# One ring of three PSUM banks for the max pass and the tasks of a Trainium2 transformer block

## The chip, the cores and the metric

The kernel runs on one core of a Trainium2 chip. The metric is the device time of one launch in microseconds (us). Work is spread over TensorE (PE in the profile, its weight loads PEld), VectorE (DVE), ScalarE (ACT), GpSimd (POOL) and SyncE (SP), which issues the DMAs. Each engine runs its own queue in order; engines wait for each other on semaphores. PSUM, where TensorE writes its results, has eight banks of 128 partitions by 512 f32 values.

## The reference

One transformer block, on 8 batches of 1024 rows by 256 columns, in f32:

```python
mod = (silu(c) @ wmod).reshape(8, 6, 1, 256)
sa, ca, ga, sb, cb, gb = (mod[:, i] for i in range(6))   # ga, gb: sign kept, |.| at least 0.25
h = layernorm(x) * (1 + ca) + sa
Q = ((h @ W_dq) @ W_uq).reshape(8, 1024, 16, 16)
ckv = h @ W_dkv
K, V = (ckv @ W_uk).reshape(...), (ckv @ W_uv).reshape(...)
s = where(causal, Q·K / 4, -inf)                          # per batch and head, 1024 x 1024
x = x + ga * (softmax(s) @ V).reshape(8, 1024, 256) @ W_o
h = layernorm(x) * (1 + cb) + sb
x = x + gb * ((h @ W1[b].T + b1[b]) @ W2[b].T + b2[b])    # W1[b] 1024 x 256, W2[b] 256 x 1024
```

## The kernel before

The kernel is a pipeline over the 8 batches. While batch b is in attention, the same loop does the first half of batch b+1 ("pre": layernorm, projections) and the second half of batch b-1 ("post": output projection, second layernorm, the two linear layers merged into one matrix w12). A prologue does the "pre" of batch 0 and an epilogue the "post" of batch 7. The first batch has no "post" and the last has no "pre"; the six between them, batches 1 to 6, are alike.

A batch is 48 slots: 4 groups of 4 heads, and per group 12 steps (qh, kb), one for each half of the query rows and each block of 128 keys at or below the diagonal. In a slot, TensorE does in this order (`iteration`, L1033): the scores of heads 0 and 1 (`score_tile`), one max tile (m0), the scores of heads 2 and 3, one max tile (m1), the weighted values of the slot before (`weigh`, L1029, into the bank `u`), the max tiles up to three in all (m2; four where the slot has six or more, `before_tasks`, L173), the slot's task, and the remaining max tiles. ScalarE takes the exponentials out of the score banks `st` (L633). VectorE and ScalarE go through the same slots, each in its own queue.

**The max pass.** The softmax needs the largest score of each row before the exponential. So every score is computed twice: in the max pass, query rows lie on the partitions, and TensorE multiplies a tile of up to 128 x 512 scores in bf16 (`max_tile`, L996), which VectorE reduces along its columns: a diagonal tile head by head with the mask added (L735, up to four instructions a tile), any other tile in one instruction (L739). A group has 38 max tiles (`NMAX`). They are computed three slots ahead of the group that needs them (`LEAD`), spread over 12 slots by a planner (`maxima_of`, L164) which weighs TensorE's columns in a slot against VectorE's other work there; "tile (g, n)" is tile n of group g. The tiles go through two banks of PSUM, `sm[:, n % 2]`: tile n waits until VectorE has taken tile n-2 (L993).

**The tasks.** All other matmuls of a batch, 41 tasks in a full batch, one in each of 41 slots, stand in a table of slots: v (slots 0, 43, 44, 46), w12 (1, 2), bias (4), max_t (9, 21, 33, 45), ln1_t (10, 11, 13, 14), attn_out (12, 17, 23, 24), down (15, 16), up (18, 19, 20, 22 and 26 to 29), ln2_t (30, 31, 32, 34), ffn (35 to 38) and w2_t (39 to 42). Inside the batches every task writes the one scratch bank `sc` and waits until the task before it has been taken, by ScalarE or by VectorE (max_t, w12, bias, attn_out, ffn). All of them count in one semaphore, `scratch_taken`; the same count says that a task's producer is done (`PRODUCER`, L131). In the prologue and the epilogue, where no scores are in flight, tasks go round five banks, `sc` and the four of `st` (L289). The eight banks of PSUM are `st` 4, `sm` 2, `u` 1, `sc` 1.

**The row maxima.** After a group's last max tile, the task max_t transposes the 128 x 32 maxima into its bank. VectorE's `max_rows` (L748) then splits the negated values into three bf16 parts: a TENSOR_SCALAR from PSUM (L754), a SCALAR_TENSOR_TENSOR that writes what is left to `mrow_r` in SBUF (L756), a CAST of `mrow_r` (L759) and a subtraction from `mrow_r` (L761). SyncE moves the parts by DMA into three extra rows of `qs` (L397); TensorE waits for that (`m_loaded`) at the first slot of the group.

**What else stands in these queues.** VectorE does the layernorm of batch b+1 in slots 2 to 10: statistics, moments, and two normalising instructions each in slots 7, 8, 9 and 10 (`normalised`, L721; from SBUF to SBUF). It does the statistics of the second layernorm in the attn_out slots. GpSimd multiplies the attention output of batch b-1 by the inverse sums in two instructions (`normalise`, L530), works out rstd (L524, in two places of a batch), splits the projected q and k into bf16 parts (L313 to L316) and adds the bias rows (L538).

## Time and profile before

| | |
|---|---|
| time, median of 3 runs | 1509.59 us (1506.3 to 1510.71) |
| profiled execution, its own time | 1506.01 us |
| its span in the trace | 1504.3 us |
| mean granted TensorE clock | 0.957 |
| PE busy | 1315.6 us (87%), 8744 matmuls |
| PEld busy | 647.2 us (43%) |
| DVE busy | 1117.8 us (74%), 3284 instructions |
| ACT busy | 772.9 us (51%) |
| POOL busy | 332.1 us (22%) |

The span runs from the first to the last instruction in the trace; the execution's own time is 1.7 us more. Busy is the time in which an engine has an instruction running; the shares are of the span. Matmuls overlap in TensorE's pipeline, so their recorded lengths can add up to more than its busy time. The granted clock is what the throttle let TensorE have, 1.00 being 2.4 GHz. The loop of batch 0 starts at 100.8 us in the trace, batch 3 at 602.48 and batch 4 at 776.40.

### The profile page before, as it was taken

The page shows a single profiled execution, that of the slowest core. Times are in us where ns is not written, and L with a number is a line of the kernel's source. Part 1 is how long each engine was busy: PE and PEld are TensorE (multiplying, and loading weights), DVE is VectorE, ACT ScalarE, POOL GpSimd, SP SyncE. Part 2 cuts the span into 40 slices and gives each one's busy share as a digit, 9 for nine tenths or more (in the row PEclk, how much of TensorE's full clock was granted, in tenths as well). Part 3 has the DMA queues.
Part 4 walks back from the last instruction along what each step waited for, and adds up shares of the span by engine and source line. Part 5 has one row for each costly group of instructions (what it writes and reads, how often), then busy time and mean ns, then how long its engine had stood idle before and what let it go on. Part 6 is the DMA issues. An engine that isn't in the chain of part 4 may idle for free.

```text
span 1504.3 us, 24761 instructions
## 1 busy us (share of the span) xinstructions
PE 1315.6 (87%) x8744; PEld 647.2 (43%) x8744; DVE 1117.8 (74%) x3284; ACT 772.9 (51%) x1106; POOL 332.1 (22%) x291
## 2 busy tenths in 40 slices
PE   2579989898998999989998999989998999989965
PEld 2224334444553445444544445544454445534434
DVE  5588767878778787778777787778878687768513
ACT  1216656465545565546564565445654565555630
POOL 5300330116001350015301260013501062010103
PEclk9769989999999999999999999999999999999987
DMA  2770286506762175604864086511865057520141
GB/s 86 135 147 30 62 151 120 111 11 128 152 143 59 44 156 118 137 29 90 149 144 101 1 148 167 112 55 55 148 144 107 29 110 145 114 87 11 36 117 38
DMA packets 99468, 147.73 MB, mean 98 GB/s; under 512 B 17608, under 2 KB 53896, under 8 KB 99344
## 3 DMA queue, kind: packets, MB, share of 16 engines
q1 hardware_dynamic: 99344, 146.15, 45.5%
q8 instruction: 69, 1.13, 0.3%
q14 instruction: 55, 0.45, 0.1%
HBM read 102.31 MB, written 34.62 MB: 91 GB/s over the span
## 4 chain that ended last, share of the span: by engine, by line
PE 62%; DVE 26%; issue 5%; DMA 3%; POOL 1%; SPq 1%; ACT 1%; DVEq 0%; ACTq 0%; POOLq 0%
PE sm L996 15%; PE u L1029 13%; PE st L1013 11%; DVE sm L735 8%; DVE mx L739 5%; DVE xn L721 4%; PE sc L963 3%; PE sc L978 3%; PE sc L983 3%; PE sc L942 2%; PE st L1011 2%; PE sc L935 2%; DVE mx L735 2%; PE sc L939 2%; PE sc L946 2%
## 5 line engine op out<-in xcount | busy, mean ns | idle before, releaser
L633 ACT ACTIVATE prob<-st 128x1024 f32<-128x1024 f32 (+3 forms) x768 | 590.4, 813 | 431.6 <-PE st L1013 428.1
L735 DVE CUSTOM_DVE_ANT_0 sm<-sm,mask_qk 128x128 f32<-128x128 f32 (+3 forms) x1024 | 484.0, 511 | 145.1 <-PE sm L996 138.9
L996 PE MATMUL sm<-ks,qs 96*128 96x512 bf16 (+3 forms) x1536 | 457.7, 339 | 118.4 <-DVE mx L735 78.3
L1013 PE MATMUL st<-qs,ks 99*128 99x512 bf16 (+3 forms) x1536 | 414.9, 332 | 0.6 <-ACT prob L633 0.5
L739 DVE TENSOR_REDUCE mx<-sm 128x1 f32<-128x512 f32 x512 | 336.2, 686 | 55.0 <-PE sm L996 53.3
L1029 PE MATMUL u<-prob,vs 128*32 128x512 f32 (+3 forms) x3072 | 329.2, 502 | 3.0 <-ACT us L621 2.7
L996 PEld LDWEIGHTS sm<-ks,qs 96*128 96x128 bf16 x1536 | 138.4, 98 | 411.3 <-DVE mx L735 220.5
L1011 PE MATMUL st<-mask_kq,ident_b 128*128 128x128 bf16 x1024 | 209.3, 224 | 7.7 <-DMA qs<-mrow 7.7
L1013 PEld LDWEIGHTS st<-qs,ks 99*128 99x128 bf16 x1536 | 151.4, 100 | 119.7 <-issue 21.5
L524 POOL TENSOR_TENSOR rstd<-var,half 128x8 f32<-128x8 f32 x16 | 26.3, 1643 | 656.2 <-DVE var L715 656.2
L735 DVE DVE_READ_ACCUMULATOR2_ANT mx<- 128x1 f32 x1024 | 142.6, 139 | 0.0
L313 POOL TENSOR_TENSOR up_r<-up_f,parts 128x512 f32<-128x512 f32 x60 | 69.5, 1159 | 307.0 <-ACT parts L604 303.9
L1011 PEld LDWEIGHTS st<-mask_kq,ident_b 128*128 128x128 bf16 x1024 | 101.9, 100 | 49.8 <-ACT prob L633 12.7
L1029 PEld LDWEIGHTS u<-prob,vs 128*32 128x32 f32 x3072 | 62.0, 108 | 110.5 <-issue 92.3
L581 ACT ACTIVATE hT<-sc,mod_b 128x512 f32<-128x512 f32 x58 | 45.1, 778 | 84.4 <-PE sc L935 84.4
L841 DVE TENSOR_TENSOR w<-sc,w 128x512 f32<-128x512 f32 x57 | 39.4, 692 | 62.4 <-PE sc L983 33.5
L530 POOL TENSOR_TENSOR uc<-uc,w 128x1024 f32<-128x1024 f32 x16 | 37.3, 2353 | 180.5 <-DMA w<-inv_scratch 180.5
L316 POOL TENSOR_TENSOR parts<-up_r,parts 128x512 bf16<-128x512 f32 x60 | 69.5, 1158 | 4.7
L603 ACT ACTIVATE up_f<-sc 128x512 f32<-128x512 f32 x57 | 34.0, 597 | 70.4 <-PE sc L942 68.8
L314 POOL TENSOR_TENSOR parts<-up_f,parts 128x512 bf16<-128x512 f32 x60 | 69.9, 1165 | 0.0
L978 PE MATMUL sc<-wo_g,uc 128*128 128x256 f32 x232 | 55.6, 383 | 0.0
L963 PE MATMUL sc<-w2T,w 128*128 128x256 f32 x240 | 54.4, 379 | 0.0
(124 smaller groups left out, 1038.7 us busy)
## 6 DMA issues: line engine op xcount, KB each, us to landing
parts_scratch<-parts SPq DMA_DIRECT2D x32, 768.0 KB, 7.4
qs<-parts_scratch SPq DMA_DIRECT2D x192, 128.0 KB, 4.7
ks<-parts_scratch SPq DMA_DIRECT2D x192, 128.0 KB, 7.4
w<-L_ffn_W_dram SPq DMA_DIRECT2D x16, 1024.0 KB, 5.3
xa<-L_attn_x_dram SPq DMA_DIRECT2D x8, 1024.0 KB, 5.7
uc<-us SPq DMA_DIRECT2D x128, 64.0 KB, 2.4
w<-L_attn_x_dram SPq DMA_DIRECT2D x8, 1024.0 KB, 5.7
w<-inv_scratch SPq DMA_DIRECT2D x16, 512.0 KB
```

What stands on the lines that cost most here:

```text
L313: ops.tensor_tensor(up_r[:], f, p[:, 0, :], ALU.subtract).then_inc(s["split_step"], 1)
L314: ops.tensor_tensor(p[:, 1, :], f, p[:, 0, :], ALU.subtract).then_inc(s["split_step"], 1)
L316: ops.tensor_tensor(p[:, 2, :], up_r[:], p[:, 1, :], ALU.subtract)\
L633: nc.scalar.activation(prob[:, n % 2, 2 * pair:2 * pair + 2, q0:NQ], st[:, pair, :, q0:NQ], ACT.Exp, scale=SCALE).then_inc(s["exped"], 1)
L735: last = nc.vector.tensor_tensor_reduce(out=scores, in0=scores, in1=mask_qk[:, NQ - w:NQ], scale=1.0, scalar=LOWEST, op0=ALU.add, op1=ALU. ...
L739: last = nc.vector.tensor_reduce(dst, sm[:, n % 2, 0:nh * w].rearrange("p (h k) -> p h k", h=nh), AX, ALU.max)
L963: last = mm(sc_[:, 0:D], w1[:, o, i * P:(i + 1) * P], w2T[:, o, :], start=(o == 0), stop=(o == KO - 1))
L978: last = mm(sc_[:, j * D:(j + 1) * D], uc[:, k, (2 * i + j) * P:(2 * i + j + 1) * P], wo_g[:, k, :], start=(k == 0), stop=(k == KD - 1))
L996: last = mm(sm[:, n % 2, j * w:(j + 1) * w], qs[0:ROWS, h, qb * P:(qb + 1) * P], ks[0:ROWS, h, k0:k0 + w], start=True, stop=True)
L1011: mm(st[:, pair, j, q0:q0 + P], ident_b[:], mask_kq[:], start=True, stop=False, skip_group_check=True)
L1013: last = mm(st[:, pair, j, q0:NQ], ks[:, h, kb * P:(kb + 1) * P], qs[:, h, qh * NQ + q0:(qh + 1) * NQ], start=not diagonal, stop=True, ski ...
L1029: last = mm(u[j * VC:(j + 1) * VC, q0:NQ], vs[:, kb, g * GH + j, :], prob[:, n % 2, j, q0:NQ], start=(kb == 0), stop=(kb == (qh + 1) * QB ...
```

## The change

`sc` goes, and `sm` has three banks (`RING`). The max tiles and the tasks of all eight batches are written down in one list in the order in which TensorE does them (`ring_order`). Each item of the list takes the next bank of the ring, and waits for the item three places before it to be taken (`leave_ring`): a max tile by VectorE (`max_taken`), a task by whoever takes it. The single count `scratch_taken` is split for this into `scalar_took` and `vector_took`; a task's wait for its producer becomes a wait of its own. The max tiles of the very first group keep `n % 2`. The prologue and the epilogue go round five banks as before, with `sm[:, 2]` in the place of `sc`.

`mrow_r` goes too: what is left of the row maxima lies in columns 128 to 255 of the PSUM bank from which it is worked out (`rest`). The bank is free for the next item after the fourth instruction of the split, where `sc` was free after the second; `m_split_step` counts four steps a group in place of three.

The order of the work on each engine, the planner and the table of tasks stay as they are. The core of the diff:

```diff
-        def __init__(self, base, tasks, banks=1):
-            self.base, self.tasks, self.banks = base, tasks, banks
+        def __init__(self, before, tasks):
+            self.tasks = tasks
             self.at = {task: i for i, task in enumerate(tasks)}
+            self.base, self.taken_before = before["all"], before
+            self.turn = {}
+            for task in tasks:
+                self.turn[task] = sum(taker(other) == taker(task) for other in self.turn) + 1
         def done(self, task):
             return self.base + self.at[task] + 1
-        def bank(self, task):
-            return self.at[task] % self.banks
+        def took(self, task):
+            return taker(task), self.taken_before[taker(task)] + self.turn[task]
+    def taker(task):
+        return {"max_t": "rows", "w12": "vector", "bias": "vector", "attn_out": "vector", "ffn": "vector"}.get(task[0], "scalar")
...
+    def parts_of_slot(slot, pre, post):
+        maxima = [m for m in maxima_of(slot) if m[0] < G or pre]
+        tasks = [(kind, task) for kind, task in slot_tasks[slot] if wanted(kind, pre, post)]
+        n = before_tasks(maxima)
+        return maxima[0:1], maxima[1:2], maxima[2:n], tasks, maxima[n:]
+    RING = 3
+    ring_order = [("max", 0, g, n) for g, n in EARLY]
+    for b in range(B):
+        for slot in range(NSL):
+            m0, m1, m2, tasks, m3 = parts_of_slot(slot, b < B - 1, b > 0)
+            ring_order += [("max", b, g, n) for g, n in m0 + m1 + m2] + [("task", b, task) for _, task in tasks]
+            ring_order += [("max", b, g, n) for g, n in m3]
+    ring_place = {item: i for i, item in enumerate(ring_order)}
+    phase_of = [first] + [steady(b) for b in range(1, B - 1)] + [last_phase]
...
-        mrow_r = sb("mrow_r", [GH * T, P])
...
-        sm = ps("sm", [P, 2, NQ])
+        sm = ps("sm", [P, RING, NQ])
         u = ps("u", [P, NQ])
-        sc = ps("sc", [P, NQ])
...
         def taken(phase, task):
-            return phase.done(task) + 1
-        scratch_banks = [sc[:]] + [st[:, i // 2, i % 2, :] for i in range(4)]
-        def scratch(phase, task):
-            return scratch_banks[phase.bank(task)]
+            who, count = phase.took(task)
+            return (s["m_split_step"], 4 * count) if who == "rows" else (s[who + "_took"], count)
+        side_banks = [sm[:, 2, :]] + [st[:, i // 2, i % 2, :] for i in range(4)]
+        def on_side(phase):
+            return phase is prologue or phase is epilogue
+        def scratch(phase, b, task):
+            if on_side(phase):
+                return side_banks[phase.at[task] % SIDE_BANKS]
+            return sm[:, ring_place["task", b, task] % RING, :]
+        def max_bank(b, g, n):
+            return sm[:, n % 2 if b == 0 and g == 0 else ring_place["max", b, g, n] % RING, :]
+        def leave_ring(eng, item):
+            place = ring_place[item]
+            if place >= RING:
+                before = ring_order[place - RING]
+                if before[0] == "max":
+                    eng.wait_ge(s["max_taken"], (before[1] * G + before[2]) * NMAX + before[3] + 1)
+                else:
+                    eng.wait_ge(*taken(phase_of[before[1]], before[2]))
+            else:
+                eng.wait_ge(s["max_taken"], NMAX)
+                eng.wait_ge(*taken(prologue, UPS[1][-1]))
...
-                sp.wait_ge(s["m_split_step"], b * G * 3 + g * 3 + 3)
+                sp.wait_ge(s["m_split_step"], (b * G + g) * 4 + 4)
...
+                bank = max_bank(b, g, n)
                 dst = (mx[:, g % 2, h0:h0 + nh, qb] if k0 == 0 else mx2[:, g % 2, h0:h0 + nh, qb - QB])
                 if diagonal:
                     for j in range(nh):
-                        scores = sm[:, n % 2, j * w:(j + 1) * w]
+                        scores = bank[:, j * w:(j + 1) * w]
...
-                base = b * G * 3 + g * 3
+                base = (b * G + g) * 4
                 dve.wait_ge(s["scratch_ready"], phase.done(("max_t", g)))
                 dve.wait_ge(s["m_loaded"], b * G * 48 + (g + 1) * 48)
-                m = scratch(phase, ("max_t", g))[0:GH * T, 0:P]
+                bank = scratch(phase, b, ("max_t", g))[0:GH * T, :]
+                m, rest = bank[:, 0:P], bank[:, P:2 * P]
                 nc.vector.tensor_scalar(mrow[:, g % 2, 0, :], m, -1.0, None, ALU.mult).then_inc(s["m_split_step"], 1)
                 dve.wait_ge(s["m_split_step"], base + 1)
-                nc.vector.scalar_tensor_tensor(out=mrow_r[:], in0=m, scalar=-1.0, in1=mrow[:, g % 2, 0, :],
-                                               op0=ALU.mult, op1=ALU.subtract).then_inc(s["scratch_taken"], 1)
-                dve.wait_ge(s["scratch_taken"], taken(phase, ("max_t", g)))
-                nc.vector.tensor_copy(mrow[:, g % 2, 1, :], mrow_r[:]).then_inc(s["m_split_step"], 1)
+                nc.vector.scalar_tensor_tensor(out=rest, in0=m, scalar=-1.0, in1=mrow[:, g % 2, 0, :],
+                                               op0=ALU.mult, op1=ALU.subtract).then_inc(s["m_split_step"], 1)
                 dve.wait_ge(s["m_split_step"], base + 2)
-                nc.vector.tensor_tensor(mrow[:, g % 2, 2, :], mrow_r[:], mrow[:, g % 2, 1, :], ALU.subtract)\
+                nc.vector.tensor_copy(mrow[:, g % 2, 1, :], rest).then_inc(s["m_split_step"], 1)
+                dve.wait_ge(s["m_split_step"], base + 3)
+                nc.vector.tensor_tensor(mrow[:, g % 2, 2, :], rest, mrow[:, g % 2, 1, :], ALU.subtract)\
                   .then_inc(s["m_split_step"], 1)
...
-            def task_in(phase, task, batch):
+            def task_in(phase, b, task, batch):
                 name, i = task[0], task[-1]
-                sc_ = scratch(phase, task)
-                if phase.banks > 1:
-                    at = phase.at[task]
-                    free = phase.base + 1 if at == 0 else phase.done(task) - (phase.banks - 1) if at >= phase.banks else 0
-                    ready = taken(phase, PRODUCER[task]) if task in PRODUCER else 0
-                    if max(free, ready) > 0:
-                        pe.wait_ge(s["scratch_taken"], max(free, ready))
-                else:
-                    pe.wait_ge(s["scratch_taken"], phase.done(task))
+                sc_ = scratch(phase, b, task)
+                if not on_side(phase):
+                    leave_ring(pe, ("task", b, task))
+                elif phase is epilogue and phase.at[task] == 0:
+                    pe.wait_ge(s["scalar_took"], to_epilogue["scalar"])
+                    pe.wait_ge(s["vector_took"], to_epilogue["vector"])
+                elif phase.at[task] >= SIDE_BANKS:
+                    pe.wait_ge(*taken(phase, phase.tasks[phase.at[task] - SIDE_BANKS]))
+                if task == V[-1]:
+                    pe.wait_ge(*taken(prologue if b == 0 else phase_of[b - 1], PRODUCER[task]))
+                elif task in PRODUCER:
+                    pe.wait_ge(*taken(phase, PRODUCER[task]))
+                if name == "w12" and i == 0:
+                    pe.wait_ge(*taken(phase_of[b - 1], W2_T[-1]))
+                if name == "ffn" and i == 0:
+                    pe.wait_ge(*taken(phase, W12[-1]))
...
-                pe.wait_ge(s["max_taken"], b * G * NMAX + g * NMAX + n + 1)
+                if b > 0 or g > 0:
+                    leave_ring(pe, ("max", b, g, n))
+                elif n > 1:
+                    pe.wait_ge(s["max_taken"], n - 1)
+                bank = max_bank(b, g, n)
                 for j in range(nh):
                     h = g % G * GH + h0 + j
-                    last = mm(sm[:, n % 2, j * w:(j + 1) * w], qs[0:ROWS, h, qb * P:(qb + 1) * P],
+                    last = mm(bank[:, j * w:(j + 1) * w], qs[0:ROWS, h, qb * P:(qb + 1) * P],
                               ks[0:ROWS, h, k0:k0 + w], start=True, stop=True)
```

## Rows read from the trace of the kernel before

**Rows 1.** Waits, whole run: engine, tile, line, releaser: us in total, times, longest.
```profile
PEld u L1029 <- issue: 92.3, 308, 0.9
...
PE sm L996 <- DVE mx L735: 78.3, 107, 4.5
...
PE sm L996 <- DVE mx L739: 24.5, 59, 0.6
```

**Rows 2.** Windows: batch 3 in stages (slots 0, 3, 11, 13, 18, 23, 31, 42).
```profile
core 0: us, PE busy (x) PEld busy (x) DVE busy (x) ACT busy (x) POOL busy (x), PEclk, DMA share, GB/s
602.48:619.70 17.22, 16.61 (x101) 10.43 (x98) 10.64 (x34) 5.92 (x8) 0.00 (x0) 1.00 0.92 165
619.70:640.63 20.93, 19.25 (x144) 7.62 (x143) 20.00 (x63) 13.46 (x17) 3.26 (x2) 1.00 0.37 105
640.63:653.58 12.95, 8.68 (x52) 4.90 (x50) 8.50 (x23) 4.75 (x7) 3.04 (x2) 0.74 0.24 83
653.58:672.49 18.91, 18.19 (x120) 8.86 (x118) 13.30 (x38) 10.15 (x15) 0.00 (x0) 1.00 0.01 2
672.49:691.15 18.66, 16.90 (x104) 6.45 (x103) 15.90 (x50) 11.47 (x16) 10.31 (x9) 1.00 0.01 2
691.15:720.99 29.84, 26.35 (x178) 12.83 (x177) 25.80 (x72) 17.67 (x28) 18.10 (x16) 1.00 0.79 146
720.99:757.45 36.46, 35.64 (x264) 19.58 (x263) 28.69 (x84) 20.77 (x30) 6.31 (x9) 1.00 0.81 157
757.45:776.40 18.95, 18.39 (x140) 8.90 (x138) 15.08 (x52) 12.09 (x18) 0.00 (x0) 1.00 0.34 103
sum 173.92, PE 160.01 PEld 79.56 DVE 137.91 ACT 96.28 POOL 41.02; mean PE 20.00 PEld 9.94 DVE 17.24 ACT 12.03 POOL 5.13
```

**Rows 3.** Timeline of TensorE in batch 3: max tiles that wait, and two that don't.
```profile
start us, us, engine line op out<-in xcount [idle before <-releaser]
...
604.38 0.39 PE L996 MATMUL sm<-ks,qs 96*128 96x512 bf16 x1 [0.19 <-DVE mx L735]
...
613.88 0.39 PE L996 MATMUL sm<-ks,qs 96*128 96x512 bf16 x1 [0.41 <-DVE mx L739]
...
619.27 0.60 PE L996 MATMUL sm<-ks,qs 96*128 96x512 bf16 x2
...
645.30 0.50 PE L996 MATMUL sm<-ks,qs 96*128 96x384 bf16 x1 [4.27 <-DVE mx L735]
...
690.12 0.34 PE L996 MATMUL sm<-ks,qs 96*128 96x384 bf16 x1 [1.25 <-DVE mx L735]
```

**Rows 4.** Timeline of VectorE and GpSimd in slots 9 to 11 of batch 3.
```profile
639.02 4.65 POOL L530 TENSOR_TENSOR uc<-uc,w 128x1024 f32<-128x1024 f32 x2 [5.66 <-DMA w<-inv_scratch]
639.15 0.28 DVE L756 SCALAR_TENSOR_TENSOR mrow_r<-sc,mrow 32x128 f32<-32x128 f32 x1
639.46 1.98 DVE L759 CAST mrow<-mrow_r 32x128 bf16<-32x128 f32 x1
641.48 2.33 DVE L761 TENSOR_TENSOR mrow<-mrow_r,mrow 32x128 bf16<-32x128 f32 x1
643.74 0.72 DVE L721 TENSOR_SCALAR xn<-xa,mean,rstd 128x256 f32<-128x256 f32 x2
```

**Rows 5.** By source line, whole run: count, shortest/median/longest ns, first and last start.
```profile
L759 DVE CAST mrow<-mrow_r x32: 214/214/2146, 95.0 to 1411.6; 32x128 bf16<-32x128 f32 x32
L761 DVE TENSOR_TENSOR mrow<-mrow_r,mrow x32: 278/280/2330, 95.2 to 1411.8; 32x128 bf16<-32x128 f32 x32
```

**Rows 6.** Timeline of three engines in slots 18 to 21 of batch 3.
```profile
674.72 0.55 DVE L735 CUSTOM_DVE_ANT_0 sm<-sm,mask_qk 128x384 f32<-128x384 f32 x1
...
675.63 1.02 PE L942 MATMUL sc<-cqT,wuq 128*128 128x512 f32 x2
...
677.27 0.59 ACT L604 ACTIVATE parts<-sc 128x512 bf16<-128x512 f32 x1
...
677.75 0.38 PE L996 MATMUL sm<-ks,qs 96*128 96x512 bf16 x1
...
688.11 1.16 DVE L761 TENSOR_TENSOR mrow<-mrow_r,mrow 32x128 bf16<-32x128 f32 x1
```

**Rows 7.** Timeline of VectorE in slot 9 of batch 1.
```profile
295.06 2.74 DVE L721 TENSOR_SCALAR xn<-xa,mean,rstd 128x256 f32<-128x256 f32 x2
```

More of the change, by code:

```diff
@@ L106, in build, with later @@
     class Phase:
-        def __init__(self, base, tasks, banks=1):
-            self.base, self.tasks, self.banks = base, tasks, banks
+        def __init__(self, before, tasks):
+            self.tasks = tasks
             self.at = {task: i for i, task in enumerate(tasks)}
+            self.base, self.taken_before = before["all"], before
+            self.turn = {}
+            for task in tasks:
+                self.turn[task] = sum(taker(other) == taker(task) for other in self.turn) + 1
         def done(self, task):
             return self.base + self.at[task] + 1
-        def bank(self, task):
-            return self.at[task] % self.banks
+        def took(self, task):
+            return taker(task), self.taken_before[taker(task)] + self.turn[task]
+    def taker(task):
+        return {"max_t": "rows", "w12": "vector", "bias": "vector", "attn_out": "vector", "ffn": "vector"}.get(task[0], "scalar")
+    def later(before, tasks, times=1):
+        return {who: count + times * sum(who in ("all", taker(task)) for task in tasks) for who, count in before.items()}
     def tasks_of(*kinds):
@@ L124, in build @@
     EPILOGUE = tasks_of("post")
-    to_first = len(PROLOGUE)
-    to_steady = to_first + len(FIRST)
-    to_last = to_steady + (B - 2) * len(STEADY)
-    prologue = Phase(0, PROLOGUE, 5)
+    start_count = {"all": 0, "rows": 0, "vector": 0, "scalar": 0}
+    to_first = later(start_count, PROLOGUE)
+    to_steady = later(to_first, FIRST)
+    to_last = later(to_steady, STEADY, B - 2)
+    to_epilogue = later(to_last, LAST)
+    prologue = Phase(start_count, PROLOGUE)
     PRODUCER = {task: LN1_T[task[-1] * KD + KD - 1] for task in DOWN}
@@ L738, in maximum @@
                 else:
-                    last = nc.vector.tensor_reduce(dst, sm[:, n % 2, 0:nh * w].rearrange("p (h k) -> p h k", h=nh), AX,
+                    last = nc.vector.tensor_reduce(dst, bank[:, 0:nh * w].rearrange("p (h k) -> p h k", h=nh), AX,
                                                    ALU.max)
@@ L851, in iteration @@
                         if kind == "att" or (kind == "pre" and pre) or (kind == "post" and post):
-                            task_out(phase, task, b if task[0] == "max_t" else b - 1)
+                            task_out(phase, b, task, b if task[0] == "max_t" else b - 1)
                     for m in maxima[before_tasks(maxima):]:
@@ L1035, in iteration @@
                     g, n = divmod(slot, NST)
-                    maxima = [m for m in maxima_of(slot) if m[0] < G or pre]
+                    m0, m1, m2, tasks, m3 = parts_of_slot(slot, pre, post)
                     if n == 0:
@@ L1040, in iteration @@
                     score_tile(b, slot, 0)
-                    for m in maxima[0:1]:
+                    for m in m0:
                         max_tile(b, *m)
                     score_tile(b, slot, 1)
-                    for m in maxima[1:2]:
+                    for m in m1:
                         max_tile(b, *m)
@@ L1047, in iteration @@
                         weigh(b, slot - 1)
-                    for m in maxima[2:before_tasks(maxima)]:
+                    for m in m2:
                         max_tile(b, *m)
-                    for kind, task in slot_tasks[slot]:
-                        if kind == "att" or (kind == "pre" and pre) or (kind == "post" and post):
-                            batch = b if task[0] == "max_t" else b + {"pre": 1, "att": 0, "post": -1}[kind]
-                            task_in(phase, task, batch)
-                    for m in maxima[before_tasks(maxima):]:
+                    for kind, task in tasks:
+                        batch = b if task[0] == "max_t" else b + {"pre": 1, "att": 0, "post": -1}[kind]
+                        task_in(phase, b, task, batch)
+                    for m in m3:
                         max_tile(b, *m)
@@ L1069, in _ @@
                         max_tile(0, 0, n)
-                task_in(prologue, task, 0)
+                task_in(prologue, 0, task, 0)
             for m in EARLY:
@@ L1075, in _ @@
             for task in EPILOGUE:
-                task_in(epilogue, task, B - 1)
+                task_in(epilogue, B, task, B - 1)
 def kernel(**inputs):
```

51 lines of the change are left out of this document (26 added, 25 removed).

## The prediction

> **What bounds the kernel now.** I read the waits of the whole run first, then one batch out of the six alike, cut into stages, then the places in it where an engine stands still.
>
> TensorE (PE) is the busiest engine, and what it waits for inside the batches is one thing: a max tile that finds neither of its two banks free. Recorded idle for it is 78.3 + 24.5 = 102.8 us of 1504.3 [rows 1]. It is more than that: a 512-column matmul is recorded as 0.38 to 0.39 us long, yet two take 0.60 together [rows 3], so the next may start 0.22 after, and each wait hides about 0.17 under the tail of the matmul ahead. Batch 3 (602.48 to 776.40) has 18 such waits, together 13.4 us as recorded and near 16.5 with the tails; rows 3 give three of them and the largest, 4.27 us.
>
> Is it then VectorE that is too slow? Over batch 3 it is busy 137.9 of 173.9 us, so it idles 36 us while PE idles 13.9 [rows 2]. Neither is the bound by itself: they take turns at waiting for each other, and the stages of rows 2 show where. Given as PE idle / VectorE idle: slots 0-2 0.61/6.58, slots 3-10 1.68/0.93, slots 11-12 4.27/4.45, slots 13-17 0.72/5.61, slots 18-22 1.76/2.76, slots 23-30 3.49/4.04, slots 31-41 0.82/7.77, slots 42-47 0.56/3.87. A deeper ring can give back in a stage at most the smaller of the two, since both engines must get through the same tiles.
>
> The 4.27 us wait is of another kind. At slot 9 VectorE splits the row maxima while GpSimd multiplies by the inverse sums for 4.65 us from 639.02 [rows 4]. The CAST, 0.21 us at its best, takes 1.98, and the subtraction, 0.28 at its best, takes 2.33 [rows 4, 5]; both end as one of the two GpSimd multiplies ends. Two normalising instructions and tile (2,1) come after them, and (2,3) waits for that tile's bank. TensorE's granted clock then averages 0.74 in this stage, which is 6.7 us at 1.2 GHz after the long stand, and is 1.00 in the others, 2.4 GHz [rows 2].
>
> **The change, part by part.**
>
> *A third bank for max tiles.* Where no task stands among the three items ahead, tile n waits for n-3 in place of n-2, a whole VectorE tile less (0.55 to 0.70 us). Where a task stands directly ahead, or the task is two items ahead and VectorE's own, little or nothing is won.
>
> *Tasks pay for it.* Before, a task waited for the task before it, long gone. Now it waits for the item three before it, usually the first max tile of its slot. What max tile m2 no longer waits, the task behind it may wait. At slot 18 the first tile drains at 674.72 + 0.55 = 675.27 and the "up" task started at 675.63 [rows 6]: PE can come 0.3 us early there and no more. And the tile three behind a task waits for ScalarE: that "up" starts at 675.63, ScalarE is done at 677.86, and PE reached the tile at 677.75 [rows 6], so 0.1 us is lost. There are eight "up" tasks a batch; four have so little room.
>
> *Stage by stage, for batch 3.* Slots 0-2: of two recorded waits [rows 3], the one at 604.38 only moves (the v task and the tile behind it need the same tile drained); the one at 613.88 (0.41 + 0.17) goes, since the item three before is the w12 task: 0.6. Slots 3-10: VectorE is busy 20.0 of 20.93, so PE only runs ahead; VectorE wins back its idle for the bias task and the like, less than half of 0.93: 0.4. Slots 13-17: 0.5 of 0.72. Slots 18-22: the wait at 690.12 (1.25) follows a blocked row split and nearly all of it goes (1.0); the one at slot 18 moves to "up" (0.1): 1.1. Slots 23-30: five waits, 3.49 against 4.04, but VectorE's idle there is mostly for PE's long tasks and for GpSimd's rstd; a third: 1.1. Slots 31-41: 0.82 and the tails, with 7.77 of VectorE idle behind it: 1.2. Slots 42-47: 0.5. Sum 5.4.
>
> *The rest in PSUM.* CAST and subtraction now read one operand from PSUM. The instruction of this shape in the trace, PSUM with SBUF in, took 0.28 us while GpSimd was at work (639.15, [rows 4]). So I take 0.28 for each: 0.06 more where the CAST was free, 2.05 and 1.7 less at slot 9, 0.88 less where the subtraction took 1.16 at slot 21 ([rows 6]; counted above). The bounds are 0.21 and 2.33 [rows 5]. But at slot 9 the block does not go, it passes on. The CAST starts at 639.46, so the split would end near 640.1, and the two normalising instructions come next. They read and write SBUF: in batch 1, under the same multiplies, the two took 2.74 us against 0.72 [rows 4, 7]. In the kernel now, each multiply that ends lets one VectorE instruction through; so the first ends near 641.5, the second near 643.9, and (2,1) begins near 643.9 instead of 644.46, where the pair ends now: 0.55 us won a batch, no more, and the low clock stays.
>
> The Trainium skill (SBUF — State Buffer, Who interferes with whom) says that a VectorE instruction with at most one SBUF input, outside the two-port modes, does not contend with GpSimd. [...]
>
> *More waits on PE's queue.* Some 20 tasks a batch now carry a second wait. I cost it at nothing: weight loads of u, which carry such waits, sit 92.3 us for "issue" in 308 cases [rows 1], all while the matmuls ahead still run. Without that cover it would be about 0.1 each (0.3 a case, less the tail), 2 us a batch; that end is in the range.
>
> *Sum.* 5.4 + 0.55 = 6.0 us a batch, 36 us for the six batches with all their tasks. The first and the last batch have other tasks and I take 3.5 us each, a little over half of a full batch: 7. The profiled execution took 1506.0 us (span 1504.3 and 1.7 around it); less 43 is 1463. The median of the runs is 3.6 above that execution, so 1467 for the runs.
>
> Bounds of the sum: low, only what no later wait can take back (the waits at 613.88 and 690.12, one in slots 31-41, the 0.55, some 3.2 a batch) is 19 + 2, giving 1489 in the runs. High, the smaller idle in every stage (0.61 + 0.93 + 0.72 + 1.76 + 3.49 + 0.82 + 0.56 = 8.9), the 0.55 and 2.7 of tails is 12.1 a batch, and 10 for the two others: 83, giving 1427.
>
> **The rivals.**
>
> *The wait only moves to the tasks (0.13).* 41 tasks a batch take a bank each, nearly one per slot. If each hands on what m2 wins, what is left is the row split: 0.88 at slot 21 and 0.55 at slot 9, 1.4 a batch or 9 us: 1501. For it: the 0.3 us at slot 18. Against it: VectorE idles 36 us a batch, and many waits stand where no task is close ahead.
>
> *The block at slot 9 breaks (0.11).* If the normalising instructions are not held, or come before the multiplies, (2,1) starts 3.4 us earlier or more, PE's 4.27 falls under 1, and the low clock with it (6.7 us at half speed, part of it idle, about 2.5): 6 a batch on top, 36 in all: 1431. Half of it if one multiply is dodged: 1449. Against it: rows 7, and the time: the pair would end 1.75 us after the multiply's start (639.46 and 0.6 of split and 0.72, less 639.02), and VectorE has but 0.93 us of idle in slots 3-10 to come earlier by.
>
> *Slower (0.04).* ScalarE's turn on a task now holds a max bank. All else in the ring was free in time by the old trace, so only this can cost: 0.1 at four "up" tasks. To end above 1514 it must eat the 6.0 and 0.7 more per batch, 0.16 us at every one of the 41 tasks; that begins where ScalarE comes to a task 0.16 later than PE needs it, and ScalarE is busy 96 of 174 us [rows 2]. Price: about 1516.
>
> **How the numbers follow.** My forecast has 0.72: 1467, its own range 1450 to 1482. The range for 8 in 10 takes in the half-broken block, most of the low bound and some of the first rival: 1436 to 1494. A measurement of this kernel can tell about 0.3% (4.5 us) from no change. Faster by more: the forecast, the second rival and 0.08 of the first, 0.91. Within: the other 0.05 of the first. Slower: 0.04.
>
> **What would show it.** Right: TensorE's recorded wait for max banks falls from 102.8 to about 65, and what is left of it is mostly the six waits at slot 11, still near 4 us each; CAST and subtraction never above 0.3; two normalising instructions of 2 us and more at slot 9; short waits of "up" and attn_out tasks on VectorE, which were none before. Wrong: a slot 11 without a wait, tasks that wait 0.5 us and more in most slots, or score tiles at a group's start that wait for the row maxima's DMA, because PE has come too near to them.

## The result, and the profile after

The changed kernel takes 1464.89 us (median of 4 runs, 1460.78 to 1470.02) against 1509.25 before: a ratio of 0.971, 95% interval 0.9675 to 0.9745. Forecast were 1467, with 1450 to 1482 as the likeliest case's own range. The total came out; the way to it did not. The profiled execution took 1466.27 us, its span is 1464.3, so 40.0 us of span are gone. Below, each stage of the six batches alike (1 to 6): what was forecast for batch 3, and what the traces show, as the stage's length before less its length after.

| slots | forecast | measured, mean of batches 1 to 6 | lowest and highest batch |
|---|---|---|---|
| 0-2 | 0.6 | 0.77 | 0.77, 0.77 |
| 3-10 | 0.4 | 1.08 | 0.90, 1.13 |
| 11-12 | 0.55 | 1.00 | -1.45, +4.65 |
| 13-17 | 0.5 | 0.42 | 0.40, 0.50 |
| 18-22 | 1.1 | 0.87 | 0.86, 0.87 |
| 23-30 | 1.1 | **-0.87** | -1.33, -0.03 |
| 31-41 | 1.2 | 0.92 | 0.28, 1.19 |
| 42-47 | 0.5 | 0.37 | 0.31, 0.63 |
| sum | 6.0 | 4.56 | 2.2, 9.6 |

Six batches gave 27.3 us (36 were forecast); prologue, first and last batch and epilogue gave the other 12.8 (7 were forecast). First the waits of the whole run, to be set beside [rows 1] (engine, tile, line, releaser: us in total, times, longest). L1062 is the max tile, L1004 the up task, L1077 a group's first score tile, L1095 the weighted values; L788 and L792 are VectorE's reductions.

```profile
PEld u L1095 <- issue: 92.3, 288, 0.9
...
PE sm L1062 <- DVE mx L788: 35.9, 46, 4.7
...
PE sm L1004 <- DVE mx L788: 13.6, 12, 2.1
...
PE st L1077 <- DMA qs<-mrow: 9.4, 6, 6.2
...
PE sm L1062 <- DVE mx L792: 4.1, 15, 0.3
```

Max tiles wait 40.0 us for a bank, where it was 102.8 before and "about 65" was forecast; 18.8 of the 40.0 are four stands at slot 11. A new row has come in: the up tasks wait 13.6 us for max tiles, up to 2.1 at a time. Attn_out, ln1_t and v wait 1.9, 1.2 and 1.2 more. Score tiles wait 9.4 us for the DMA of the row maxima, 7.7 before. The second wait on TensorE's queue shows nowhere: no row has TensorE itself (PE) idle for "issue" at a task of the batches. (The "issue" row of 92.3 us, as in [rows 1], is that of the weighted values, whose waits the change leaves alone.)

The windows of batch 3 in the same stages, to be set beside [rows 2]:

```profile
core 0: us, PE busy (x) PEld busy (x) DVE busy (x) ACT busy (x) POOL busy (x), PEclk, DMA share, GB/s
591.01:607.46 16.45, 16.38 (x101) 10.44 (x98) 10.53 (x34) 5.74 (x8) 0.00 (x0) 1.00 0.90 175
607.46:627.49 20.03, 19.22 (x144) 7.49 (x143) 19.63 (x65) 13.56 (x17) 2.40 (x2) 1.00 0.41 110
627.49:640.87 13.38, 8.69 (x53) 4.91 (x50) 8.96 (x21) 4.75 (x7) 4.11 (x2) 0.74 0.25 81
640.87:659.28 18.41, 18.21 (x119) 8.86 (x118) 13.16 (x38) 10.10 (x15) 0.00 (x0) 1.00 0.01 2
659.28:677.08 17.80, 17.54 (x105) 6.54 (x104) 14.97 (x50) 11.36 (x16) 10.32 (x9) 1.00 0.00 0
677.08:708.18 31.10, 28.33 (x178) 12.88 (x176) 26.06 (x71) 17.58 (x28) 17.53 (x15) 0.95 0.80 146
708.18:743.46 35.28, 35.23 (x264) 19.51 (x263) 28.59 (x84) 20.66 (x30) 6.95 (x10) 1.00 0.77 147
743.46:762.10 18.64, 18.47 (x141) 8.98 (x138) 14.81 (x52) 12.10 (x18) 0.00 (x0) 1.00 0.42 122
```

In five quiet stages (slots 0 to 2, 13 to 22 and 31 to 47) TensorE's idle time, 0.56 to 1.76 us before, is now 0.05 to 0.26: the third bank does its work. Two stages are longer than before: slots 11-12, 13.38 for 12.95, still at a clock of 0.74, and slots 23-30, 31.10 for 29.84, at 0.95 where it was 1.00.

**Slots 11 and 12.** The slot 9 to 11 stretch of batch 3 on VectorE, GpSimd and TensorE, to be set beside [rows 4] (start us, us, engine line op, names, shapes, count, idle before and releaser):

```profile
626.32 0.28 DVE L813 CAST mrow<-sm 32x128 bf16<-32x128 f32 x1
626.63 0.28 DVE L815 TENSOR_TENSOR mrow<-sm,mrow 32x128 bf16<-32x128 f32 x1
626.74 4.86 POOL L584 TENSOR_TENSOR uc<-uc,w 128x1024 f32<-128x1024 f32 x2 [6.25 <-DMA w<-inv_scratch]
626.84 4.90 DVE L773 TENSOR_SCALAR xn<-xa,mean,rstd 128x256 f32<-128x256 f32 x2
632.58 0.50 PE L1062 MATMUL sm<-ks,qs 96*128 96x384 bf16 x1 [4.69 <-DVE mx L788]
```

The split is through at once, and the hold has passed to the two normalising instructions: 4.90 us for both, and TensorE stands 4.69. Batches 1 to 4 all look so. Batches 5 and 6 do not; batch 5:

```profile
969.18 0.71 DVE L773 TENSOR_SCALAR xn<-xa,mean,rstd 128x256 f32<-128x256 f32 x2
969.79 4.71 POOL L584 TENSOR_TENSOR uc<-uc,w 128x1024 f32<-128x1024 f32 x2 [6.96 <-DMA w<-inv_scratch]
970.73 0.34 PE L1062 MATMUL sm<-ks,qs 96*128 96x384 bf16 x1 [0.50 <-DVE mx L788]
971.30 3.34 DVE L773 TENSOR_SCALAR xn<-xa,mean,rstd 128x256 f32<-128x256 f32 x2
975.23 0.34 PE L1062 MATMUL sm<-ks,qs 96*128 96x384 bf16 x1 [1.07 <-DVE mx L788]
```

Here the pair stands 0.61 us ahead of the multiplies and takes 0.71 for both; the stand of 4.7 us is gone and the clock with it (windows of batches 3 and 5, slots 11 and 12: 13.38 us at 0.74, 8.36 at 1.00). In all six batches the pair begins 4.62 to 4.68 us after its slot does. GpSimd's multiplies, released by the DMA of the inverse sums, begin 4.53 to 4.66 after it in batches 1 to 4, 5.24 and 5.55 in batches 5 and 6. It is a dead heat, decided by when a DMA lands. The recorded starts settle the order only to some 0.1 us: in batch 4 the pair begins 0.03 us ahead of the multiplies (797.71 and 797.74) and is held 4.90 us all the same; in run 1 below, one pair is held from 0.07 us ahead (797.05 and 797.12) and one is free from 0.11 us ahead (285.94 and 286.05).

**Slots 23 to 30.** GpSimd, VectorE and TensorE around slot 28 of batch 3:

```profile
695.00 1.16 POOL L370 TENSOR_TENSOR parts<-up_r,parts 128x512 bf16<-128x512 f32 x1
696.24 1.15 POOL L367 TENSOR_TENSOR up_r<-up_f,parts 128x512 f32<-128x512 f32 x1
695.03 2.51 DVE L773 TENSOR_SCALAR xn<-w,mean,rstd 128x256 f32<-128x256 f32 x2
698.38 1.12 PE L1004 MATMUL sm<-cqT,wuk 128*128 128x512 f32 x2 [2.08 <-DVE mx L788]
```

The same two normalising instructions in the kernel before:

```profile
708.27 1.60 DVE L721 TENSOR_SCALAR xn<-w,mean,rstd 128x256 f32<-128x256 f32 x2
```

The normalising pair of slot 27, of the second layernorm, takes 2.51 us (1.60 before): GpSimd is at work on its splits all the while, from 695.00 to 697.39. And the up task stands 2.08 us for the max tile three places ahead, which comes behind that pair on VectorE. The same stand is in all six batches; behind it the mean clock of the stage is 0.95 in batches 2, 3, 4 and 6 and 1.00 in batches 1 and 5, and the stage is some 1.25 us longer in those four.

### The profile page after: what moved, and what is told of

It is laid out like the page before. It is cut to its first block, busy times and chain, and to the rows that moved or that the text cites. A ratio compares the mean times of both kernels' runs of the same rounds, so it can differ in the third digit from the quotient of the medians.

```text
span 1464.3 us, 24903 instructions
## 1 busy us (share of the span) xinstructions
PE 1320.0 (90%) x8744; PEld 646.2 (44%) x8744; DVE 1099.4 (75%) x3284; ACT 769.8 (53%) x1106; POOL 333.1 (23%) x291
## 3 DMA queue, kind: packets, MB, share of 16 engines
q8 instruction: 69, 1.13, 0.3%
## 4 chain that ended last, share of the span: by engine, by line
PE 60%; DVE 27%; issue 5%; DMA 3%; POOL 1%; ACT 1%; SPq 1%; DVEq 0%; ACTq 0%; POOLq 0%
PE sm L1062 13%; PE u L1095 13%; PE st L1079 11%; DVE sm L788 9%; DVE xn L773 4%; DVE mx L792 4%; PE sm L1040 4%; PE sm L1025 4%; PE sm L1045 3%; PE sm L1004 3%; PE st L1077 3%; DVE stats L750 2%; DVE mx L788 2%; PE sm L997 2%; PE sm L1001 2%
## 5 line engine op out<-in xcount | busy, mean ns | idle before, releaser
L788 DVE CUSTOM_DVE_ANT_0 sm<-sm,mask_qk 128x128 f32<-128x128 f32 (+3 forms) x1024 | 480.7, 515 | 132.8 <-PE sm L1062 129.4
L1062 PE MATMUL sm<-ks,qs 96*128 96x512 bf16 (+3 forms) x1536 | 456.2, 340 | 55.9 <-DVE mx L788 35.9
L792 DVE TENSOR_REDUCE mx<-sm 128x1 f32<-128x512 f32 x512 | 334.9, 687 | 48.6 <-PE sm L1062 45.2
L1095 PE MATMUL u<-prob,vs 128*32 128x512 f32 (+3 forms) x3072 | 329.2, 503 | 1.3 <-ACT us L674 1.0
L1062 PEld LDWEIGHTS sm<-ks,qs 96*128 96x128 bf16 x1536 | 138.8, 98 | 330.8 <-DVE mx L788 109.4
L1077 PE MATMUL st<-mask_kq,ident_b 128*128 128x128 bf16 x1024 | 208.4, 223 | 9.5 <-DMA qs<-mrow 9.4
L788 DVE DVE_READ_ACCUMULATOR2_ANT mx<- 128x1 f32 x1024 | 144.7, 141 | 0.0
L1077 PEld LDWEIGHTS st<-mask_kq,ident_b 128*128 128x128 bf16 x1024 | 101.4, 100 | 54.3 <-ACT prob L686 12.9
L1095 PEld LDWEIGHTS u<-prob,vs 128*32 128x32 f32 x3072 | 61.9, 108 | 115.9 <-issue 92.3
L634 ACT ACTIVATE hT<-sm,mod_b 128x512 f32<-128x512 f32 x58 | 45.1, 778 | 77.2 <-PE sm L997 77.1
L895 DVE TENSOR_TENSOR w<-sm,w 128x512 f32<-128x512 f32 x57 | 39.4, 692 | 60.6 <-PE sm L1045 33.2
L656 ACT ACTIVATE up_f<-sm 128x512 f32<-128x512 f32 x57 | 34.1, 597 | 81.4 <-PE sm L1004 76.8
L773 DVE TENSOR_SCALAR xn<-xa,mean,rstd 128x256 f32<-128x256 f32 x64 | 58.9, 963 | 1.8 <-POOL rstd L578 1.8
L1040 PE MATMUL sm<-wo_g,uc 128*128 128x256 f32 x232 | 55.7, 383 | 1.9 <-DVE mx L788 1.9
```

The costliest lines, as they stand in the source:

```text
L773: nc.vector.tensor_scalar(xn[:, t, :], src[:, t, :], mean[:, n, t:t + 1], rstd[:, n, t:t + 1], ALU.subtract, ALU.mult).then_inc(xn_ready[n ...
L788: last = nc.vector.tensor_tensor_reduce(out=scores, in0=scores, in1=mask_qk[:, NQ - w:NQ], scale=1.0, scalar=LOWEST, op0=ALU.add, op1=ALU. ...
L792: last = nc.vector.tensor_reduce(dst, bank[:, 0:nh * w].rearrange("p (h k) -> p h k", h=nh), AX, ALU.max)
L1040: last = mm(sc_[:, j * D:(j + 1) * D], uc[:, k, (2 * i + j) * P:(2 * i + j + 1) * P], wo_g[:, k, :], start=(k == 0), stop=(k == KD - 1))
L1062: last = mm(bank[:, j * w:(j + 1) * w], qs[0:ROWS, h, qb * P:(qb + 1) * P], ks[0:ROWS, h, k0:k0 + w], start=True, stop=True)
L1077: mm(st[:, pair, j, q0:q0 + P], ident_b[:], mask_kq[:], start=True, stop=False, skip_group_check=True)
```

## The experiments

Theory: the ring gives its gain in every stage; the place of the rest frees the row split, but the VectorE instructions here that work from SBUF to SBUF (CAST, subtraction, normalising) are held while GpSimd works, so the hold passes on, and whether a batch pays it at slot 11 is decided by who starts first. The rivals are named with each run. Ratios are to the kernel before, with 95% intervals.

**1. The ring, rest in SBUF.**

```diff
...
-            return (s["m_split_step"], 4 * count) if who == "rows" else (s[who + "_took"], count)
+            return (s["m_split_step"], 4 * count - 2) if who == "rows" else (s[who + "_took"], count)
...
-                m, rest = bank[:, 0:P], bank[:, P:2 * P]
+                m, rest = bank[:, 0:P], mrow_r[:]
```

> The ring of three banks as in the change, but what is left of the row maxima stays in SBUF (mrow_r) and the bank is free after the second instruction of the split, as before. Theory (the ring and the split's place in PSUM each have a share): CAST and subtraction are held again while GpSimd works, 1 us and more, at slot 9 in all six full batches and at slot 21; no batch escapes the stand at slot 11, since the held split keeps VectorE's normalising pair behind GpSimd's first multiply. Against the changed kernel it loses the two escapes (about 5 us each), up to 0.9 a batch at slot 21 and about 2 in the last batch: 1464 + 10 + 5 + 2, about 1481 us, ratio to before 0.981. Rival (the ring alone makes the whole gain, the place of the rest is worth nothing): 1465, ratio 0.971.

Measured: 1467.61 us, 0.9708 (0.9681 to 0.9734): the rival's time, but not for its reason. Batch 3:

```profile
625.36 0.21 DVE L814 CAST mrow<-mrow_r 32x128 bf16<-32x128 f32 x1
625.60 0.28 DVE L816 TENSOR_TENSOR mrow<-mrow_r,mrow 32x128 bf16<-32x128 f32 x1
625.81 4.90 DVE L774 TENSOR_SCALAR xn<-xa,mean,rstd 128x256 f32<-128x256 f32 x2
...
673.45 1.16 DVE L816 TENSOR_TENSOR mrow<-mrow_r,mrow 32x128 bf16<-32x128 f32 x1
```

I had expected the split of slot 9 to be held again. With the ring it runs ahead of the multiplies (which begin at 625.83), so its place does not matter there. At slot 21 it does: the subtraction takes 1.16, and slots 18-22 gain 0.05 us a batch in place of 0.87. In the profiled execution those 5 us were made up for by a third batch that won the heat at slot 9 (1, 5 and 6), so this run cannot price the place of the rest; run 8 does.

**2. The rest in PSUM, two banks and the scratch bank.** The bank is handed on by a wait and a semaphore increment of their own.

```diff
...
-                nc.vector.scalar_tensor_tensor(out=mrow_r[:], in0=m, ...).then_inc(s["scratch_taken"], 1)
+                nc.vector.scalar_tensor_tensor(out=rest, in0=m, ...).then_inc(s["m_split_step"], 1)
...
+                dve.wait_ge(s["m_split_step"], base + 4)
+                dve.sem_inc(s["scratch_taken"], 1)
```

> The old two banks and the scratch bank; only the rest of the row maxima lies in the scratch bank, which is free after the fourth instruction. Theory (GpSimd's hold passes on to the next VectorE instruction that works from SBUF to SBUF): CAST and subtraction take 0.28 us even inside GpSimd's multiplies, the two normalising instructions behind them take 2 us and more each, the stand at slot 11 stays near 4 us in six batches, and the gain is 0.55 at slot 9, 0.9 at slot 21 in each of six batches and about 2 in the last: about 10 us, 1499, ratio 0.993. Rival (the split itself was the block, and with it out of the way the stand at slot 11 and its low clock go): 6 us a batch, 1470, ratio 0.975. Second rival (an instruction that reads PSUM and writes SBUF is held as well): 1509, ratio 1.0.

Measured: 1507.9 us, 0.9974 (0.9956 to 0.9991). Batch 3:

```profile
641.66 4.71 POOL L529 TENSOR_TENSOR uc<-uc,w 128x1024 f32<-128x1024 f32 x2 [5.98 <-DMA w<-inv_scratch]
641.79 0.28 DVE L759 CAST mrow<-sc 32x128 bf16<-32x128 f32 x1
642.11 0.28 DVE L761 TENSOR_TENSOR mrow<-sc,mrow 32x128 bf16<-32x128 f32 x1
642.54 3.98 DVE L720 TENSOR_SCALAR xn<-xa,mean,rstd 128x256 f32<-128x256 f32 x2
```

This is the mechanism in one picture: inside the multiplies, the instructions with PSUM in take 0.28 each, and the two behind them, from SBUF to SBUF, are held. The size was too high: batches 1 to 6 gain -0.2 to 1.8 us each, where 1.5 was expected, and the last batch loses 0.9 where it was to win about 2. Slots 18-22 gain 0.46 in place of 0.9, and slots 42-47 lose 0.1 to 0.4; that the bank is handed on later is the likely reason, which no run tried by itself.

**3. The change, multiplies behind the pair of slot 9.**

```diff
-            def normalise(p):
+            def normalise(p, pre=False):
+                if pre:
+                    pool.wait_ge(xn_ready[0], (p + 3) * T + 6)
...
-                    normalise(b - 1)
+                    normalise(b - 1, pre)
```

> The changed kernel, and in batches 1 to 6 GpSimd's two multiplies wait until VectorE's normalising pair of slot 9 is done. Theory (in batches 5 and 6 the stand at slot 11 went because the pair came ahead of the multiplies by chance, in batches 1 to 4 it came behind): batches 1 to 4 become like 5 and 6, slots 11 and 12 about 5 us shorter in each: 1464 - 20, about 1444 us, ratio 0.957, the spread of the runs smaller; the pair takes 0.4 us an instruction in all six. Rival (the escape in 5 and 6 has another cause, or the hold only falls on the pair of slot 10 and on the attn_out task that waits for the multiplies): 1460 to 1466.

Measured: 1453.74 us, 0.962 (0.9596 to 0.9643), all four runs within 3 us (9 with the change). Batch 3:

```profile
615.64 0.71 DVE L775 TENSOR_SCALAR xn<-xa,mean,rstd 128x256 f32<-128x256 f32 x2
616.43 4.71 POOL L586 TENSOR_TENSOR uc<-uc,w 128x1024 f32<-128x1024 f32 x2 [7.15 <-DVE xn L775]
617.77 3.52 DVE L775 TENSOR_SCALAR xn<-xa,mean,rstd 128x256 f32<-128x256 f32 x2
621.88 0.34 PE L1064 MATMUL sm<-ks,qs 96*128 96x384 bf16 x1 [1.51 <-DVE mx L790]
```

All six batches win the heat. But it gave 11 us and not 20: the next pair, slot 10's, now meets the multiplies in every batch (3.52 us) and TensorE still stands 0.5 and 1.5 us. In batches 3 to 5 the clock of slots 11-12 is 0.83. In the profiled executions slots 11-12 of the six batches still won 14.8 us over the change; slots 23-30 gave back 5.4 of them, at clocks of 0.89 to 0.95 in all six batches (0.95 or 1.00 with the change).

**4. The kernel before, with the same wait of GpSimd.** The diff is that of run 3.

> The kernel before (two banks and the scratch bank, rest in SBUF), and in batches 1 to 6 GpSimd's two multiplies wait for VectorE's normalising pair of slot 9, so split and pair both run ahead of them. Theory (the stand at slot 11 and its low clock come from that hold and not from the number of banks): 5 to 6 us a batch in six batches, 1509 - 33, about 1476 us, ratio 0.978; the CAST 0.21 and the subtraction 0.28 at slot 9. Rival (with two banks the stand stays because VectorE is late at slot 11 anyway): within 10 us of before, ratio 0.993 to 1.0.

Measured: 1486.93 us, 0.9841 (0.9804 to 0.9877). Slots 11 and 12 of batch 3, 12.95 us at 0.74 in [rows 2]:

```profile
635.64:644.13 8.49, 6.52 (x53) 3.85 (x51) 7.40 (x19) 4.75 (x7) 4.71 (x2) 1.00 0.33 99
```

One wait on another engine is worth 4.4 to 4.6 us in each of batches 3 to 6, and no other stage of them moves by more than 0.02 (but one, by 0.54). In batches 1 and 2, at a clock of 0.83, it is 2.1 and 2.8. So the hold stood in the kernel before, apart from any bank; 5 to 6 was too much, since the hold on slot 10's pair is left.

**5. The change, multiplies behind both pairs** (the count of run 3 is 8 in place of 6).

> The changed kernel, with GpSimd's two multiplies waiting until the normalising pairs of both slot 9 and slot 10 are done. In the run that waited for slot 9's pair alone, slot 10's pair took 1.17 + 2.43 us and TensorE stood 0.68 and 1.68 us at slots 11 and 12. Theory (every VectorE instruction from SBUF to SBUF that meets a multiply is held until it ends): slot 10's pair takes 0.4 + 0.4, but the multiplies now end some 2 us later, and the attn_out task of slot 12, which needs both, waits for GpSimd 1 to 2 us in place of that: about the same time, 1448 to 1458 us. Rival (the late attn_out costs nothing, ring and queues absorb it): 1440.

Measured: 1456.38 us, 0.9622 (0.9585 to 0.9658), as the theory has it. The attn_out task of batch 3:

```profile
630.61 1.10 PE L1042 MATMUL sm<-wo_g,uc 128*128 128x256 f32 x4 [2.16 <-issue]
```

It starts when the multiplies (from 625.85, 4.65 us long) end; the profile puts the 2.16 us down to "issue". Nothing is won by holding GpSimd back alone: the work ahead of it has to be done sooner.

**6. The change, GpSimd's late splits cut to 8 columns.**

```diff
...
+                    c = 8 if t == 1 and a > 0 else NQ
...
-                    ops.tensor_tensor(up_r[:], f, p[:, 0, :], ALU.subtract).then_inc(s["split_step"], 1)
+                    ops.tensor_tensor(up_r[:, 0:c], f[:, 0:c], p[:, 0, 0:c], ALU.subtract).then_inc(s["split_step"], 1)
```

> The changed kernel, but GpSimd's bf16 splits of the projected q and k of the second half of the heads (tasks up of slots 26 to 29) work on 8 of the 512 columns in every batch after the first, so most of that work is left out. Theory (the new stand of 2.1 us of the up task at slot 28 comes from these splits, which hold VectorE's normalising pairs of slots 26 to 28): all instructions of the pairs in slots 26 to 29 take 0.4 us, the stand goes and the low clock behind it too, slots 23 to 30 take about 28 us in place of 29.9 to 31.1: 3 us a batch in six batches, 1464 - 17, about 1447 us, ratio 0.959. Rival (the up task stands there because the ring makes it wait for a max tile that VectorE reaches late anyway): 1462 to 1466.

Measured: 1448.8 us, 0.9585 (0.9537 to 0.9633). Slots 23 to 30 of batch 3:

```profile
669.57:696.72 27.15, 26.62 (x178) 12.71 (x177) 22.40 (x71) 17.56 (x28) 8.77 (x18) 1.00 0.76 145
```

All pairs of slots 26 to 29 take 0.4 us an instruction, the stage is 27.1 to 27.4 us in six batches, 2.4 to 2.7 less than before. The new stand is GpSimd's hold, and not the ring's order by itself. Part of the gain goes elsewhere in the profiled execution, which at 1457.89 us is the slowest of the four: score tiles wait 18.5 us for the DMA of the row maxima (9.4 in the changed kernel), 2.68 of it at slot 36 of batch 4.

**7. Eight normalising instructions by slot 9, multiplies behind them.**

```diff
-                    normalised(0, a, xa, range((at - 7) * 2, (at - 6) * 2))
+                    normalised(0, a, xa, range((at - 7) * 3, min((at - 6) * 3, T)))
...
+                    pool.wait_ge(xn_ready[0], (p + 3) * T + 8)
```

> The changed kernel with the eight normalising instructions of the first layernorm spread 3, 3, 2 over slots 7, 8 and 9 in place of two in each of slots 7 to 10, and GpSimd's multiplies waiting for all eight. Theory: all of them and the split run ahead of the multiplies, nothing of VectorE from SBUF to SBUF meets them, the multiplies start 0.7 us later than in the run that waited for slot 9's pair alone, and attn_out waits some 0.5 us for them; slots 11 and 12 take 8 us or less at full clock in all six batches: 1454 less 1.5 to 2.5 a batch, about 1442 us, ratio 0.955. Rival (VectorE, which sets the pace of slots 3 to 10, gives the won time back there, or attn_out's wait takes it): 1452 to 1456.

Measured: 1441.93 us, 0.9531 (0.9497 to 0.9565). Slots 11 and 12 of batch 3:

```profile
619.51:626.67 7.16, 6.59 (x52) 3.85 (x50) 4.16 (x18) 4.64 (x7) 4.68 (x2) 1.00 0.17 41
```

7.16 us at full clock, where it was 12.95 before and 13.38 with the change; 7.16 to 7.19 in five of the six batches and 8.49 in the other (batch 2), where the first score tile of slot 12 waits 1.63 us for the DMA of the row maxima. Slots 3-10 gain 0.5 us a batch in place of 1.1: VectorE gives back part of what is won.

**8. The same with the rest in SBUF** (the diffs of runs 1 and 7).

> As the run before it (3, 3, 2 and the wait for all eight), but with what is left of the row maxima in SBUF. With the lottery of slot 9 out of both kernels this prices the place of the rest alone. Theory: the split of slot 9 runs ahead of the multiplies in both and costs the same; only the split of slot 21, inside GpSimd's bf16 splits, is held, about 0.8 us a batch, and its last part reaches the DMA later in the last batch: 5 to 6 us slower than that run. Rival (the place is worth nothing anywhere): the same time within 2 us.

Measured: 1445.48 us, 0.9563 (0.952 to 0.9607); the interval overlaps that of run 7, so the 3.5 us between the medians are not established by the times. The traces show where most of it would come from. Slot 21 of batch 3:

```profile
657.04 0.21 DVE L816 CAST mrow<-mrow_r 32x128 bf16<-32x128 f32 x1
657.29 1.15 DVE L818 TENSOR_TENSOR mrow<-mrow_r,mrow 32x128 bf16<-32x128 f32 x1
```

Slots 18-22 gain 0.05 us a batch where run 7 has 0.86: some 5 us. Slots 11-12 of the last batch gain 1.3 where run 7 has 2.9, but the place of the rest alone does not make that: run 1, with the rest in SBUF too, has 2.7 there.

**9. The kernel before, with the order of run 7.**

> The kernel before (two banks and the scratch bank, rest in SBUF), with the normalising instructions 3, 3, 2 over slots 7 to 9 and GpSimd's multiplies waiting for all eight. Set against the ring with the same order and the rest in SBUF (1445 us), it prices the bare ring with no hold at slot 9 in either. Theory: slots 11 and 12 take about 7 to 8 us as with the ring, all other stages as in the kernel before: 1510 - 33, about 1477 us, ratio 0.978; the bare ring is then worth about 32 us, 0.8 + 0.4 + 0.4 + 0.05 - 0.6 + 1.1 + 0.4 a batch in the stages and the rest in the first and the last batch. Rival (the ring's gain in the other kernels came mostly from slots 11 and 12): 1460 or less.

Measured: 1479.5 us, 0.98 (0.9768 to 0.9832). Slots 11-12 take 7.08 to 7.09 us in five of the six batches. Against run 8, the bare ring is worth 34 us (1479.5 less 1445.5; 36 by the two ratios), with no hold at slot 9 in either; 32 were expected.

**10. Run 7, and the second layernorm sooner and thinner.**

```diff
...
                     statistics(1, p, x1, range(2 * i, 2 * i + 2))
-                elif at == 25:
-                    moments(1, p)
-                elif at in (26, 27, 28, 29):
-                    normalised(1, p, x1, range((at - 26) * 2, (at - 25) * 2))
+                    if i == T // 2 - 1:
+                        moments(1, p)
+                elif at in (26, 27, 28, 29, 30, 31):
+                    normalised(1, p, x1, range(0 if at == 26 else at - 24, at - 23))
```

> The fastest version so far (ring, rest in PSUM, eight normalising instructions by slot 9, multiplies behind them), and the second layernorm moved: its moments come right behind the last statistics in slot 24 in place of slot 25, and its eight normalising instructions are spread 3, 1, 1, 1, 1, 1 over slots 26 to 31 in place of two in each of slots 26 to 29. Theory (the stand of the up task at slot 28 is two held instructions in a row, 2.5 us, before the tile it waits for): the three at slot 26 run before the first split begins, no slot has more than one held instruction (1.3 us at most), the stand at slot 28 falls from 2.2 to about 1 or less and no low clock follows: slots 23 to 30 take 28 to 29 us in place of 29.9 to 32.6, 1442 less 1.5 to 2.5 a batch, about 1430 us. Rival (the same hold is only spread out and each slot loses its share, or the score tiles at slot 36 then wait for the DMA of the row maxima): 1438 to 1443.

Measured: 1426.76 us (1423.0 to 1431.38), 0.9457 (0.9422 to 0.9493): the fastest of all. Slots 23 to 30 of batch 3:

```profile
655.40:683.11 27.71, 26.73 (x177) 12.74 (x176) 23.16 (x69) 17.56 (x28) 16.15 (x14) 1.00 0.77 149
```

27.6 to 27.9 us in six batches at full clock (31.10 with the change), and no up task stands over 0.2 us: 2.1 us a batch, of the 2.6 that run 6 got by leaving most of the splits' work out. The DMA of the row maxima comes next: slots 11-12 of batch 2 take 9.88 us at a clock of 0.83, after a wait of 1.43 us for it.

## Why the total was right and some steps were not

**Right: the bank, its size and its limit.** The wait for max banks is the kernel's main idle time and a third bank gives most of it back. The five quiet stages came within 0.3 us of their terms. Slots 3-10 gave 1.08 for 0.4 (0.90 in batch 3: VectorE's idle there fell from 0.93 to 0.40, and its busy time from 20.00 to 19.63). Run 9 against run 8 prices the bare ring at 34 us; the terms that the sum gave it are 5.4 a batch and 7 beside, 39, of which some 5 belong to the split at slot 21.

**Right: CAST and subtraction at 0.28.** They are 0.277 to 0.279 in all 64 cases, and run 2 shows them so inside the multiplies. The Trainium skill (SBUF — State Buffer, Who interferes with whom) lets a VectorE instruction with at most one SBUF input, outside the two-port modes (those in which it also uses the port pair that it shares with GpSimd), run beside GpSimd. Run 2 agrees: 0.28 us at 641.79 and 642.11.

**Right in kind, wrong in place: the hold at slot 9 passes on.** I kept the moment of the multiplies fixed while I moved VectorE. Slots 0 to 8 became 1.7 us shorter (32.89 to 31.20), the multiplies came only 0.8 earlier in the batch (36.54 to 35.73), so the CAST, which began 0.44 us behind them, began 0.42 ahead. That put the pair in a dead heat with them. Four batches lost it: in place of the 0.55 that I had them win they lost 0.2 to 1.5, since the hold now begins, and ends, later in the slot. Two won it and gave 4.2 and 4.7. The mean, 1.0, hides both. The second rival ("the block at slot 9 breaks", 0.11) was thus half true, in two batches of six, and the 1.75 us by which I had the pair end behind the multiplies' start were 0.81 in batch 3 (626.84 + 0.71 less 626.74), once the split ran free. The same section of the Trainium skill says that of GpSimd and a VectorE instruction in a two-port mode, which tensor_scalar (the normalising instruction) can enter, whoever issues first gets the shared ports for the whole instruction. Batch 5 agrees, with the pair at 0.71 us, 0.61 ahead of the multiplies, and batch 3 with 4.90, 0.10 behind; batch 4, held from 0.03 ahead, is within what the records can settle.

**Wrong: "slots 23-30, a third: 1.1".** I took VectorE's idle there to be for PE's long tasks and rstd, and looked for no hold, though [rows 2] have GpSimd busy 18.10 of that stage's 29.84 us. TensorE, freed, now reaches slot 26 sooner (11.05 us after slot 23 in batch 3, 11.78 before), and GpSimd's splits with it, so that they fall on two normalising instructions in a row. The wait that the ring takes from max tile m2 then stood before the up task, 2.1 us, as the first rival says, but at one slot only. Runs 6 and 10 show the cause from two sides: with the splits cut to 8 columns, or with the pairs out of their way, the stage is 27.1 to 27.9 us.

**Mis-sized: the first and the last batch.** I took 7 us for both. It was 12.8: 1.0 in the prologue, 5.7 in batch 0, 8.3 in batch 7, less 2.1 in the epilogue. In batch 7, 2.9 of the gain stand in slots 11-12, where TensorE waited 2.79 us for the row maxima's DMA before and 1.55 after, and where slot 12 then ran at a mean clock of 0.71 before and 1.00 after. It is not the freed split: in batch 7 no part of it was held in either kernel, and the last part's DMA was issued 5.2 and 5.3 us after slot 9's start. It landed 3.4 us later before and 1.9 later after, and the kernels with two banks (runs 2, 4 and 9) have 3.3 to 3.8 like the one before; what lengthens it, no run shows. So an error of -8.7 in six batches and one of +5.8 outside them left 3 us: that the total came so close is luck.

## What to carry to other kernels

When one engine is freed, ask which events do not move with it: here a chain of DMAs fixed GpSimd's start, and 0.1 us of order decided 5 us a batch. A hold by another engine does not go away when the instruction under it is made immune; the next one inherits it, until all that can be held stands ahead of the holder. Two medians within 3 us (run 1 and the change) can hide a loss of 5 us in one stage and a won heat in another, so compare stage by stage.

## What the runs showed of the hardware

The hold works both ways: in batch 1 of run 1 the normalising pair begins at 285.94, takes 0.72 us, and the first of the multiplies, from 286.05, takes 2.84 us in place of 2.4.

TensorE's granted clock does not follow the length of a stand alone. The stand of 2.1 us at slot 28 is there in six batches of the changed kernel; the stage's clock is 1.00 in two and 0.95 in four, at a price of 1.25 us. In run 5 TensorE stands 2.2 us ahead of attn_out, and slots 11-12 have 1.00 in batches 3 to 6 and 0.84 in batches 1 and 2. What decides between them, no run here tells.
